# Second attention of a transformer chain: which head of a group a chunk holds, and unsplit operands for the weighting of the values

## Chip, cores, metric

One core of a Trainium2 chip runs the whole program in one launch. The metric is the device time of the program in microseconds (us), median of the timed runs; lower is better. All operands are 32 bit floats.

## Reference

Eight tiles of 128 tokens, `x` of 8 x 128 x 512, go through four attentions over a context of 8 x 128 x 512, each followed by a feed-forward block, with a layer norm before and a residual sum after every block. The change is in the second attention alone:

```python
def _L1_xattn_ref(query, key, value, Wq, Wk, Wv, Wo):      # DIM 512, 32 heads, 8 key/value heads, HEAD_DIM 16
    rep = NUM_HEADS // NUM_KV_HEADS                         # 4 query heads share one key head: a group
    q = (query @ Wq).reshape(b, sq, NUM_HEADS, HEAD_DIM).transpose(0, 2, 1, 3)
    k = (key @ Wk).reshape(b, sk, NUM_KV_HEADS, HEAD_DIM).transpose(0, 2, 1, 3)
    v = (value @ Wv).reshape(b, sk, NUM_KV_HEADS, HEAD_DIM).transpose(0, 2, 1, 3)
    k = jnp.repeat(k, rep, axis=1)
    v = jnp.repeat(v, rep, axis=1)
    probs = jax.nn.softmax(jnp.einsum('bhqd,bhkd->bhqk', q, k) * HEAD_DIM ** (-0.5), axis=-1)
    out = jnp.einsum('bhqk,bhkd->bhqd', probs, v)
    return out.transpose(0, 2, 1, 3).reshape(b, sq, DIM) @ Wo

x = x + _L1_xattn_ref(_layernorm(x, axis=-1), ctx_4096, ctx_4096, L1_xattn_Wq, L1_xattn_Wk, L1_xattn_Wv, L1_xattn_Wo)
```

## The kernel before

The program is a row of stages. The second attention is `attn1_stage`; the stage `norm_stage` inside it normalizes and transposes `x` into the pair `nT`, and the context stands transposed in the pair `cT`. No planner orders anything: each engine has a queue of instructions written out by hand, in program order, and semaphores (`wait_ge`, `then_inc`) tie the queues together.

**Pairs.** Most products are made with split operands: a value is held as a rounded half (`_hi`, written by ScalarE, type fp32r) and the rest (`_lo`, written by VectorE or GpSimd), and `mm3` issues three matmuls, hi x hi, hi x lo and lo x hi.

**Chunks and steps.** The 512 columns of queries are cut into `CHUNKS` = 4 chunks of 128, which are 8 heads of 16. Chunk c holds the heads 8c to 8c+7, that is two whole groups of four. A chunk goes over the 8 token tiles; one tile of one chunk is a *step*, `step(c, b)`, and there are 32. The chunk loop is a `Fori` over the first three chunks, with the last one written out.

**What PE does in a step**, in this order: `score(c, b+1)` for the next tile (two banks j = 0, 1 of four heads each, three matmuls of 512 columns for each on 64 of the 128 rows, the two banks side by side); `turn_o(c, b-1)`, one transpose; `turn_p(c, b)`, eight transposes of the probabilities; `project(...)`, a *piece*: half of a projection of 512 tokens, six matmuls of 512 columns, where `piece_of` names one for this step; `project_out(c, b-1)`, three matmuls of 512 columns; `weigh_v(c, b)`, for each of 8 heads two matmuls: the hi half of the turned probabilities against 32 columns (hi and lo of the values), the lo half against 16.

**Keys.** Four heads of a group share a key head, and their scores come out of one matmul because the keys are laid out in `kM` with four copies, each masked by `head_mask` to one head's rows. As every chunk has other groups, keys are projected and masked again for each chunk: two pieces of 512 tokens, each with a copy `k_raw` (L1052), four masked hi copies on ScalarE (L1055) and four lo ones on VectorE (L1143). `piece_of` and `k_masks_of` deal these out over the steps, so that with the queries' pieces all steps have a piece but the very first and the last chunk's steps t = 3 to 7.

**ScalarE in a step**: `hi_oT(b-1)` (L1068), `exps(b+1, 0)` (four exponentials with row sums, L1063), the hi half of both halves of the turned probabilities (L1078), `hi_q`, `hi_k`, then `exps(b+1, 1)`, and in some steps the hi halves of weights (`hi_w`, `hi_o`). **VectorE**: `row_max(b+1, 0)` and `(b+1, 1)` (L1148), `lo_oT(b-1)`, the lo half of both halves of the turned probabilities (L1171), `lo_q`, `add_y(b-1)`, the reciprocal, `lo_k`, then after the last matmul of `weigh_v` a copy and a sum that put the parts of the output together (L1180, L1182) and the multiplication by the reciprocal (`o_n`, L1185), for which `turn_o` waits. **GpSimd** makes the lo halves of the weights. **SyncE** loads the query/key weights and the output weights of the next chunk when the last ones have been split.

Two waits that the prediction speaks of:

```python
            def weigh_v(c, b):
                pe.wait_ge(s.oT_split, primed(c, NB, b))
                for h in range(HEADS):
                    if h % QUAD == 0:
                        pe.wait_ge(s.pT_split, primed(c, 2 * NB, 2 * b + h // QUAD + 1))
```

Of the kernel before, what the change touches and what calls it, by code (L numbers as in the profile page):

```python
# [21 lines left out]
ALU = mybir.AluOpType  # L22
# [798 lines left out]
def attn1_stage(nc, M, A):  # L821
# [3 lines left out]

# [11 lines left out]
    with ExitStack() as ctx:  # L837
        S = Scope(nc, M, ctx, "a1")
        raw_v = S.sb("raw_v", [P, KC, P])
        raw_qk = S.sb("raw_qk", [P, KC, 2, P])  # L840
        raw_o = S.sb("raw_o", [P, D])
# [4 lines left out]
        def load_qk(sp, c):  # L846
            sp.dma_start(raw_qk[:], A["L1_xattn_Wqk"][bass.ds(c, 1)].rearrange("g p c w n -> (g p) c w n")
                         ).then_inc(s.qk_loaded, 16)

        def load_o(sp, c):  # L850
            sp.dma_start(raw_o[:], A["L1_xattn_Wo"][bass.ds(c, 1)].rearrange("g p n -> (g p) n")).then_inc(s.o_loaded, 16)
# [9 lines left out]
        w_qk = S.pair("w_qk", [P, KC, 2, P])  # L861
        w_o = S.pair("w_o", [P, D])
        v = S.sb("v", [P, NB, P // HD, 2, HD], F32R)
# [8 lines left out]
        pT = S.pair("pT", [P, HEADS, P])  # L872
        o_sum = S.sb("o_sum", [P, HEADS, HD])
# [4 lines left out]
        s.v_val_hi, s.v_split, s.q_hi, s.k_hi, s.scored = S.sems("v_val_hi v_split q_hi k_hi scored")  # L878
        s.max_ready, s.p_turned, s.pT_hi, s.o_made = S.sems("max_ready p_turned pT_hi o_made")
        s.inverted, s.summed, s.o_normed, s.o_turned, s.oT_hi = S.sems("inverted summed o_normed o_turned oT_hi")  # L880
        s.wk_split, s.wq_split, s.o_split, s.exped = S.sems("wk_split wq_split o_split exped", primed=True)
        s.pT_split, s.oT_split, s.q_made, s.k_made = S.sems("pT_split oT_split q_made k_made", primed=True)
        s.q_split, s.k_split, s.y_made, s.y_added = S.sems("q_split k_split y_made y_added", primed=True)
        [s.k_copied] = S.sems("k_copied", primed=True)
# [5 lines left out]
        o_parts = O[:, 0:2 * P].rearrange("p (h w d) -> p h w d", w=2, d=HD)  # L890
        v_flat = v[:].rearrange("p b h w d -> p b (h w d)")
# [14 lines left out]
        def piece_of(c, b):  # L906

            t, k = b % NB, b // NB
            if t in (1, 2):
                return 0, 2 * k + 1, t - 1  # L910
            if t == 0:
                return 1, 2 * k + 1, 1
            if c is LAST:
                return None
            return {3: (1, 2 * k + 2, 0), 4: (1, 2 * k + 2, 1), 5: (0, 2 * k + 2, 0), 6: (0, 2 * k + 2, 1),
                    7: (1, 2 * k + 3, 0)}[t]

        def k_masks_of(c, b):

            t, k = b % NB, b // NB  # L920
            if t in (0, 1):
                return 2 * k + 1, ((0, 1), (2, 3))[t]
            if t in (4, 5) and c is not LAST:
                return 2 * k + 2, ((0, 1), (2, 3))[t - 4]
            return None, ()

        @block.sync
        def _(sp):
            with sp.Fori(1, CHUNKS) as c:

                sp.wait_ge(s.wk_split, primed(c, 1, 0))
                sp.wait_ge(s.wq_split, primed(c, 1, 0))
                load_qk(sp, c)
                sp.wait_ge(s.o_split, primed(c, 1, 0))
                load_o(sp, c)

        @block.tensor
        def _(pe):
            def project(c, w, piece, halves):

                made, read, weights = ((s.q_made, s.q_split, s.wq_split), (s.k_made, s.k_copied, s.wk_split))[w]
                tokens = slice(piece % 2 * HALF, (piece % 2 + 1) * HALF)
                if 0 in halves:
                    pe.wait_ge(weights, primed(c, 1, piece // 2 + 1))
                    pe.wait_ge(read, primed(c, 2, piece))
                for half in halves:
                    for k in (2 * half, 2 * half + 1):
                        last = mm3(pe, (Q_BANK, K_BANK)[w], part(w_qk, slice(None), k, w),
                                   part((M.nT, M.cT)[w], slice(None), k, tokens), k == 0, k == KC - 1)
                if 1 in halves:  # L950
                    last.then_inc(made, 1)

            def score(c, b):
                if b % 4 == 0:
                    piece = b // 4
                    pe.wait_ge(s.q_split, primed(c, 2, piece + 1))
                    pe.wait_ge(s.k_split, primed(c, 2 * QUAD, QUAD * (piece + 1)))
# [6 lines left out]
            def turn_p(c, b):  # L964
                for j in range(2):
                    pe.wait_ge(s.exped, primed(c, NB * HEADS, HEADS * b + QUAD * (j + 1)))
                    pe.wait_ge(s.pT_split, primed(c, 2 * NB, 2 * (b - 1) + j + 1 if b else 0))
# [2008 lines left out]
```

## Time and profile before

| | |
|---|---|
| runs | 2584.59, 2582.6, 2579.75 us; median 2582.6 us |
| profiled execution | 2576.43 us, its span 2574.4 us |
| busy share of the span | PE 86%, PEld (weight loads) 72%, DVE 66%, ACT 47%, POOL 13% |
| mean granted TensorE clock | 0.928 |
| `attn1_stage`, steps | the first weighting of values starts at 991.4 us, the last at 1213.4 us |

Engines: PE = TensorE matmul, PEld = its weight loads (beside PE), DVE = VectorE, ACT = ScalarE, POOL = GpSimd, SP = SyncE. A row of the timeline has start and duration in us, engine, line, operation, out<-in, the form and the count of merged instructions; brackets hold the idle time before it and who ended it. A row of the windows has the stretch, its length, busy us and instruction counts of PE, PEld, DVE, ACT and POOL, then the granted clock, the share of DMA and GB/s. [...] Matmuls are pipelined, so the distance of two starts, not a duration, is what one costs.

### The profile page before, as it was taken

How to read it: one execution, taken by the hardware profiler on the slowest of the kernel's cores; microseconds unless marked ns; L12 is line 12 of the kernel's file. 1: busy time of each engine (PE TensorE's matmuls, PEld its weight loads, DVE VectorE, ACT ScalarE, POOL GpSimd, SP SyncE). 2: the span in 40 equal slices, each digit the busy share in tenths (PEclk: the TensorE clock that was granted, in tenths of full speed). 3: DMA queues.
4: the chain of work that ended last, by engine and by line, in shares of the span. 5: the costliest groups of instructions: out<-in, count | busy, mean ns of one | idle time of the engine just before them, and what ended most of it. 6: DMA issues, size and time to landing. Idle time of an engine off the chain costs nothing. (4 is left out here: it accounts for less than half of the span.)

```text
span 2574.4 us, 35801 instructions
## 1 busy us (share of the span) xinstructions
PE 2222.9 (86%) x12142; PEld 1854.5 (72%) x12142; DVE 1687.6 (66%) x3392; ACT 1207.1 (47%) x3672; POOL 325.6 (13%) x398
## 2 busy tenths in 40 slices
PE   4999999999699989998799999999999598267842
PEld 4888888888578867776679888888888476156621
DVE  6777777777633455777546646556467688885389
ACT  4665656665422226775144435345354326643343
POOL 1222222222100001000001101011010020010000
PEclk9999999999899998998899999999999799688976
DMA  4100111000011100000110001001000310002000
GB/s 148 42 17 26 42 42 42 17 25 1 25 49 49 49 16 21 13 4 1 43 64 18 33 26 34 18 25 33 17 18 1 107 29 1 0 1 78 23 1 33
DMA packets 25569, 79.40 MB, mean 31 GB/s; under 512 B 3393, under 2 KB 9281, under 8 KB 20033
## 3 DMA queue, kind: packets, MB, share of 16 engines
q1 hardware_dynamic: 25408, 77.31, 8.6%
q8 instruction: 95, 1.56, 0.3%
q14 instruction: 66, 0.53, 0.1%
HBM read 75.20 MB, written 2.10 MB: 30 GB/s over the span
## 5 line engine op out<-in xcount | busy, mean ns | idle before, releaser
L57 PE MATMUL banks<-m_nT_hi,a_w_q_hi 128*128 128x256 f32 x512 | 150.1, 293 | 4.8 <-DVE a_w_q_lo L1747 4.8
L519 ACT ACTIVATE a_probs<-a_probs,a_neg_max 128x128 f32<-128x128 f32 x256 | 99.8, 391 | 103.8 <-DVE a_neg_max L630 103.8
L59 PE MATMUL banks<-m_nT_hi,a_w_q_lo 128*128 128x256 f32 x512 | 144.7, 283 | 0.0
L58 PE MATMUL banks<-m_nT_lo,a_w_q_hi 128*128 128x256 f32 x512 | 144.4, 282 | 0.0
L1640 ACT ACTIVATE a_pT_hi<-banks 128x1024 fp32r<-128x1024 f32 x64 | 65.9, 1029 | 142.5 <-PE banks L1511 142.5
L1732 DVE TENSOR_TENSOR a_pT_lo<-banks,a_pT_hi 128x1024 fp32r<-128x1024 f32 x64 | 78.3, 1223 | 69.0 <-ACT a_pT_hi L1640 69.0
L1612 ACT ACTIVATE a_probs<-banks,a_neg_max 128x256 f32<-128x256 f32 x256 | 117.7, 478 | 9.7 <-DVE a_neg_max L1700 9.6
L57 PE MATMUL banks<-a_w_o_hi,a_oT_hi 128*128 128x512 f32 x288 | 117.1, 407 | 2.3 <-DVE a_oT_lo L647 1.4
L57 PE MATMUL banks<-a_w_q_hi,m_nT_hi 128*128 128x512 f32 x256 | 107.9, 422 | 10.9 <-DVE a_w_q_lo L584 9.5
L58 PE MATMUL banks<-a_w_o_lo,a_oT_hi 128*128 128x512 f32 x288 | 115.7, 402 | 0.0
L59 PE MATMUL banks<-a_w_o_hi,a_oT_lo 128*128 128x512 f32 x288 | 115.4, 401 | 0.0
L1650 ACT ACTIVATE a_oT_hi<-banks 128x512 fp32r<-128x512 f32 x64 | 38.3, 598 | 139.4 <-PE banks L59 139.4
L1530 PE MATMUL banks<-a_w_o_hi,a_oT_hi 128*128 128x512 f32 x256 | 101.7, 397 | 2.1 <-ACT a_oT_hi L1650 2.1
L57 PEld LDWEIGHTS banks<-m_nT_hi,a_w_q_hi 128*128 128x128 f32 x512 | 97.7, 191 | 7.8 <-DVE a_w_q_lo L1747 5.1
L1531 PE MATMUL banks<-a_w_o_lo,a_oT_hi 128*128 128x512 f32 x256 | 101.5, 396 | 0.0
L59 PE MATMUL banks<-a_w_q_hi,m_nT_lo 128*128 128x512 f32 x256 | 101.4, 396 | 0.0
L58 PE MATMUL banks<-a_w_q_lo,m_nT_hi 128*128 128x512 f32 x256 | 101.0, 395 | 0.0
L58 PEld LDWEIGHTS banks<-m_nT_lo,a_w_q_hi 128*128 128x128 f32 x512 | 98.0, 191 | 2.7
L57 PE MATMUL banks<-m_nT_hi,f_w_gu_hi 128*128 128x512 f32 x224 | 89.6, 400 | 10.0 <-DVE f_w_gu_lo L797 10.0
L59 PEld LDWEIGHTS banks<-m_nT_hi,a_w_q_lo 128*128 128x128 f32 x512 | 97.6, 191 | 0.0
L1063 ACT ACTIVATE a_probs<-banks,a_neg_max 128x128 f32<-128x128 f32 x256 | 91.2, 383 | 3.0 <-DVE a_neg_max L1148 3.0
L804 DVE TENSOR_TENSOR f_prod<-f_gated,banks 128x512 f32<-128x512 f32 x28 | 19.3, 688 | 111.5 <-PE banks L59 111.5
(461 smaller groups left out, 7421.0 us busy)
## 6 DMA issues: line engine op xcount, KB each, us to landing
a_raw_q<-in_L_xattn_Wq SPq DMA_DIRECT2D x16, 1024.0 KB, 4.9
a_raw_o<-in_L_xattn_Wo SPq DMA_DIRECT2D x16, 1024.0 KB, 5.0
f_raw_gu<-in_L_ffn_Wgu SPq DMA_DIRECT2D x7, 1024.0 KB, 4.9
a_raw_kv<-in_L_xattn_Wkv SPq DMA_DIRECT2D x12, 512.0 KB, 5.6
f_weights<-in_L_ffn_gate_up SPq DMA_DIRECT2D x22, 256.0 KB, 5.9
f_raw_d<-in_L_ffn_Wd SPq DMA_DIRECT2D x7, 512.0 KB, 3.6
f_weights<-in_L_ffn_down SPq DMA_DIRECT2D x11, 256.0 KB, 3.3
m_x<-in_x SPq DMA_DIRECT2D x1, 2048.0 KB, 8.5
```

What stands on the lines that cost most here:

```text
L57: pe.matmul(out, sh, mh, start=first, stop=False)
L58: pe.matmul(out, sh, ml, start=False, stop=False)
L59: return pe.matmul(out, sl, mh, start=False, stop=last)
L519: act.activation(probs[:, h, :], probs[:, h, :], ACT.Exp, bias=neg_max[:, h:h + 1], accum_out=sums[:, h:h + 1]).then_inc(s.exped, 1)
L804: dve.tensor_tensor(prod[:, u % 2, :], gated[:, u % 2, :], U[u % 2], ALU.mult).then_inc(s.multiplied, 1)
L1063: act.activation(probs[:, b % 2, n, :], scores[:, j, h, :], ACT.Exp, bias=neg_max[:, b % 2, n:n + 1], accum_out=sums[:, b % 2, n:n + 1]).t ...
L1530: pe.matmul(Y, oT[0][:, tile_of(h)], w_o[0][:, h], start=h == 0, stop=False)
L1531: pe.matmul(Y, oT[0][:, tile_of(h)], w_o[1][:, h], start=False, stop=False)
L1612: act.activation(probs[:, h, :], scores[:, h, :], ACT.Exp, bias=neg_max[:, h:h + 1], accum_out=sums[:, h:h + 1]).then_inc(s.exped, 1)
L1640: act.activation(pT[0][:], PT, ACT.Copy).then_inc(s.pT_hi, 1)
L1650: act.activation(oT[0][:], O, ACT.Copy).then_inc(s.oT_hi, 1)
L1732: dve.tensor_tensor(pT[1][:], PT, f32(pT[0][:]), ALU.subtract).then_inc(s.pT_split, 1)
```

## The change

- Chunk c now holds head c of each of the 8 groups, so all chunks need the same keys. Keys are projected and masked once: the piece of the first 512 tokens ahead of the steps, the other's masks inside step 0. In chunk order only queries' pieces are left, in steps t = 1, 2 and (not in the last chunk) 5, 6.
- The columns of the weights for a chunk are gathered on the core: all query/key weights are loaded in one transfer and all output weights in eight transfers of 16 partitions, ahead of the steps; four small copies then gather a chunk's query columns. For the first chunk VectorE makes the lo halves of the weights, which GpSimd made before.
- The values and the turned probabilities are no longer split. `weigh_v` has one matmul of 16 columns for each head, both operands plain 32 bit floats. ScalarE copies the low half of the turned probabilities, VectorE the high half. The copy and the sum ahead of `o_n` are gone.

```diff
-        raw_qk = S.sb("raw_qk", [P, KC, 2, P])
-        raw_o = S.sb("raw_o", [P, D])
+        raw_qk = S.sb("raw_qk", [P, CHUNKS, KC, 2, P])
+        raw_o = S.sb("raw_o", [P, CHUNKS, D])
...
             sp.dma_start(raw_v[:], A["L1_xattn_Wv"]).then_inc(s.v_loaded, 16)
-            load_qk(sp, 0)
+            sp.dma_start(raw_qk[:], A["L1_xattn_Wqk"].rearrange("g p c w n -> p g c w n")).then_inc(s.qk_loaded, 16)
             sp.dma_start(head_mask[:], A["head_mask"]).then_inc(s.mask_loaded, 16)
-            load_o(sp, 0)
+            rows = A["L1_xattn_Wo"].rearrange("g p n -> (g p) n").rearrange("(g j d) n -> g d j n", j=CHUNKS, d=HD)
+            for g in range(HEADS):
+                sp.dma_start(raw_o[g * HD:(g + 1) * HD], rows[g]).then_inc(s.o_loaded, 16)
...
             if t in (1, 2):
-                return 0, 2 * k + 1, t - 1
...
+                return 2 * k + 1, t - 1
+            if t in (5, 6) and c is not LAST:
+                return 2 * k + 2, t - 5
+            return None
...
             def score(c, b):
                 if b % 4 == 0:
...
-                    pe.wait_ge(s.k_split, primed(c, 2 * QUAD, QUAD * (piece + 1)))
+                    pe.wait_ge(s.k_split, QUAD if b % NB == 0 else 2 * QUAD)
...
                 for h in range(HEADS):
                     if h % QUAD == 0:
-                        pe.wait_ge(s.pT_split, primed(c, 2 * NB, 2 * b + h // QUAD + 1))
-
-                    first = (c + b // NB) * (4 * HD) + (h // QUAD) * (2 * HD)
-                    pe.matmul(O[:, 2 * h * HD:2 * (h + 1) * HD], pT[0][:, h], v_flat[:, b % NB, bass.ds(first, 2 * HD)],
-                              start=True, stop=False)
-                    last = pe.matmul(O[:, 2 * h * HD:(2 * h + 1) * HD], pT[1][:, h], v_flat[:, b % NB, bass.ds(first, HD)],
-                                     start=False, stop=True)
+                        pe.wait_ge(pT_copied[h // QUAD], primed(c, NB, b + 1))
+
+                    group = slice(h * HD, (h + 1) * HD)
+                    last = pe.matmul(O[:, group], pT[:, h], v[:, b % NB, group], start=True, stop=True)
```

ScalarE in a step:

```diff
                 if steps_on(c, b):
                     exps(c, b + 1, 0)
-                for j in range(2):
-                    act.wait_ge(s.p_turned, nth(c, 2 * NB, 2 * b + j + 1))
-                    act.activation(pT[0][:, QUAD * j:QUAD * (j + 1)], PT[:, j].rearrange("p (h q) -> p h q", q=P),
-                                   ACT.Copy).then_inc(s.pT_hi, 1)
-                if not first and (t == 2 or t == 6 and c is not LAST):
-                    hi_q(c, piece_of(c, b)[1])
-                hi_k(c, *k_masks_of(c, b))
+                act.wait_ge(s.p_turned, nth(c, 2 * NB, 2 * b + 1))
+                act.wait_ge(s.o_made, nth(c, NB, b))
+                act.activation(pT[:, 0:QUAD], PT[:, 0].rearrange("p (h q) -> p h q", q=P),
+                               ACT.Copy).then_inc(s.pT_low_copied, 1)
+                if t == 2 or t == 6 and c is not LAST:
+                    hi_q(c, piece_of(c, b)[0])
+                if first:
+                    hi_k(1)
                 if steps_on(c, b):
                     exps(c, b + 1, 1)
                 if t == 0:
                     hi_o(c, b // NB)
-                if t in (1, 3) and c is not LAST:
-                    hi_w(c, {1: 1, 3: 0}[t], b // NB + 1)
+                if t == 3 and c is not LAST:
+                    hi_wq(c, b // NB + 1)
```

VectorE in a step:

```diff
-                for j in range(2):
-                    dve.wait_ge(s.pT_hi, nth(c, 2 * NB, 2 * b + j + 1))
-                    dve.tensor_tensor(pT[1][:, QUAD * j:QUAD * (j + 1)], PT[:, j].rearrange("p (h q) -> p h q", q=P),
-                                      f32(pT[0][:, QUAD * j:QUAD * (j + 1)]), ALU.subtract).then_inc(s.pT_split, 1)
...
+                dve.wait_ge(s.p_turned, nth(c, 2 * NB, 2 * b + 2))
+                dve.wait_ge(s.o_made, nth(c, NB, b))
+                dve.tensor_copy(pT[:, QUAD:], PT[:, 1].rearrange("p (h q) -> p h q", q=P)).then_inc(s.pT_high_copied, 1)
...
-                lo_k(c, *k_masks_of(c, b))
+                if first:
+                    lo_k(1)
                 dve.wait_ge(s.o_made, nth(c, NB, b + 1))
-                dve.tensor_copy(o_sum[:], o_parts[:, :, 1, :]).then_inc(s.summed, 1)
-                dve.wait_ge(s.summed, nth(c, 2 * NB, 2 * b + 1))
-                dve.tensor_tensor(o_sum[:], o_parts[:, :, 0, :], o_sum[:], ALU.add).then_inc(s.summed, 1)
                 dve.wait_ge(s.inverted, nth(c, NB, b + 1))
-                dve.wait_ge(s.summed, nth(c, 2 * NB, 2 * b + 2))
-                dve.tensor_tensor(o_n[:].rearrange("p (h d) -> p h d", d=HD), o_sum[:],
+                dve.tensor_tensor(o_n[:].rearrange("p (h d) -> p h d", d=HD), O[:, 0:P].rearrange("p (h d) -> p h d", d=HD),
                                   inv_sums[:].unsqueeze(2).to_broadcast([P, HEADS, HD]), ALU.mult).then_inc(s.o_normed, 1)
```

## Rows read from the trace of the kernel before

**Rows 1.** Windows: all steps; the second chunk's; three steps without a piece

```profile
991.40:1213.80 222.40, 207.75 (x1205) 168.07 (x1205) 161.02 (x349) 155.92 (x634) 13.40 (x10) 0.90 0.03 9
...
1049.50:1107.00 57.50, 54.16 (x320) 43.78 (x320) 41.52 (x91) 41.52 (x168) 3.83 (x3) 0.94 0.04 14
...
1188.20:1207.80 19.60, 18.59 (x102) 14.80 (x102) 14.82 (x34) 12.16 (x58) 0.00 (x0) 0.75 0.00 1
```

**Rows 2.** Timeline of one step without a piece, in the last chunk

```profile
1190.07 0.51 PE L57 MATMUL banks<-a_kM_hi,a_qT_hi 64*128 64x512 f32 x2
...
1191.10 1.28 DVE L1148 TENSOR_REDUCE a_neg_max<-banks 128x4 f32<-128x512 f32 x2
...
1191.51 1.91 PE L969 MATMUL banks<-m_ident,a_probs 128*128 128x128 f32 x8
1191.75 0.28 ACT L1068 ACTIVATE a_oT_hi<-banks 128x128 fp32r<-128x128 f32 x1 [2.52 <-PE banks L987]
1191.93 0.36 ACT L1063 ACTIVATE a_probs<-banks,a_neg_max 128x128 f32<-128x128 f32 x1
...
1193.30 1.11 ACT L1078 ACTIVATE a_pT_hi<-banks 128x512 fp32r<-128x512 f32 x2
...
1193.95 1.29 DVE L1171 TENSOR_TENSOR a_pT_lo<-banks,a_pT_hi 128x512 fp32r<-128x512 f32 x2 [1.37 <-ACT a_pT_hi L1078]
...
1194.79 0.25 PE L979 MATMUL banks<-a_v,a_pT_hi 128*128 128x32 f32 x1 [0.16 <-DVE a_pT_lo L1171]
...
1196.64 0.51 PE L57 MATMUL banks<-a_kM_hi,a_qT_hi 64*128 64x512 f32 x2
```

**Rows 3.** Timeline of PE in a step with a piece, second chunk

```profile
1046.07 0.33 PE L987 MATMUL banks<-m_ident,a_o_n 128*128 128x128 f32 x1 [0.20 <-DVE a_o_n L1185]
...
1047.03 0.48 PE L57 MATMUL banks<-c_cT_hi,a_w_qk_hi 128*128 128x512 f32 x1
...
1048.50 0.40 PE L57 MATMUL banks<-a_w_o_hi,a_oT_hi 128*128 128x512 f32 x1
...
1048.97 0.40 PE L59 MATMUL banks<-a_w_o_hi,a_oT_lo 128*128 128x512 f32 x1
```

**Rows 4.** Groups by line: the keys' masked copies, hi and lo

```profile
L1143 DVE SCALAR_TENSOR_TENSOR a_kM_lo<-a_k_raw,a_head_mask,a_kM_hi 128x512 fp32r<-128x512 f32 x32 | 23.0, 764 | 12.0 <-ACT a_kM_hi L1055 12.0
...
L1055 ACT ACTIVATE a_kM_hi<-a_k_raw,a_head_mask 128x512 fp32r<-128x512 f32 x32 | 21.5, 733 | 0.3
```

**Rows 5.** Timeline: weight loads of unsplit matmuls, last stage, eight in the code

```profile
2473.84 1.86 PEld L2649 LDWEIGHTS banks<-f_raw_b,f_xT 128*128 128x128 f32 x16 [1.37 <-issue]
2473.87 2.02 PE L2649 MATMUL banks<-f_raw_b,f_xT 128*128 128x128 f32 x16 [1.21 <-ACT f_xT L2691]
```

**Rows 6.** Timeline of PE at a granted clock of 0.50, last step

```profile
1212.94 0.63 PE L58 MATMUL banks<-a_w_o_lo,a_oT_hi 128*128 128x512 f32 x1
1213.37 0.63 PE L59 MATMUL banks<-a_w_o_hi,a_oT_lo 128*128 128x512 f32 x1
...
1213.87 0.36 PE L981 MATMUL banks<-a_v,a_pT_lo 128*128 128x16 f32 x1
...
1216.85 0.36 PE L981 MATMUL banks<-a_v,a_pT_lo 128*128 128x16 f32 x1
```

**Rows 7.** Timeline ahead of the steps: the weights' load, their first use, output weights

```profile
951.93 0.43 SPq L847 DMA_DIRECT2D a_raw_qk<-in_L_xattn_Wqk  x1
...
973.22 0.40 PE L57 MATMUL banks<-c_cT_hi,a_w_qk_hi 128*128 128x512 f32 x1
...
994.57 0.63 ACT L1041 ACTIVATE a_w_o_hi<-a_raw_o 128x512 fp32r<-128x512 f32 x1
```

**Rows 8.** DMA issues of 2048 KB: KB each, median us to landing

```profile
a_features<-in_ctx SPq DMA_DIRECT2D x1, 2048.0 KB, 10.9
```

**Rows 9.** Windows around transposes of the normalized input, nothing else on PE

```profile
956.00:958.90 2.90, 2.90 (x14) 2.58 (x13) 2.90 (x7) 1.80 (x3) 0.00 (x0) 0.50 0.01 3
958.90:962.00 3.10, 2.50 (x17) 1.67 (x16) 3.10 (x7) 2.74 (x5) 0.00 (x0) 1.00 0.00 0
```

More of the change, by code:

```diff
@@ L937, in _, with q_columns, k_columns, project_k @@
+        def q_columns(w, chunk, c):
+            to_group, from_group = group_columns(w, chunk, 0)
+            return to_group, from_group[:, :, :, bass.ds(HD * c, HD)]
+        def k_columns(w, chunk):
+            to_group, from_group = group_columns(w, chunk, 1)
+            return to_group, from_group[:, :, :, 0:HD]
         @block.tensor
         def _(pe):
-            def project(c, w, piece, halves):
-                made, read, weights = ((s.q_made, s.q_split, s.wq_split), (s.k_made, s.k_copied, s.wk_split))[w]
+            def project_k(piece):
+                pe.wait_ge(s.wk_split, CHUNKS)
+                pe.wait_ge(s.k_copied, piece)
+                for k in range(KC):
+                    last = mm3(pe, K_BANK, part(w_k, slice(None), k),
+                               part(M.cT, slice(None), k, slice(piece * HALF, (piece + 1) * HALF)), k == 0, k == KC - 1)
+                last.then_inc(s.k_made, 1)
+            def project_q(c, piece, halves):
@@ L942, in project @@
                 tokens = slice(piece % 2 * HALF, (piece % 2 + 1) * HALF)
                 if 0 in halves:
-                    pe.wait_ge(weights, primed(c, 1, piece // 2 + 1))
-                    pe.wait_ge(read, primed(c, 2, piece))
+                    pe.wait_ge(s.wq_split, primed(c, CHUNKS, CHUNKS * (piece // 2 + 1)))
+                    pe.wait_ge(s.q_split, primed(c, 2, piece))
                 for half in halves:
                     for k in (2 * half, 2 * half + 1):
-                        last = mm3(pe, (Q_BANK, K_BANK)[w], part(w_qk, slice(None), k, w),
-                                   part((M.nT, M.cT)[w], slice(None), k, tokens), k == 0, k == KC - 1)
+                        last = mm3(pe, Q_BANK, part(w_q, slice(None), k), part(M.nT, slice(None), k, tokens),
+                                   k == 0, k == KC - 1)
@@ L950, in project @@
                 if 1 in halves:
-                    last.then_inc(made, 1)
+                    last.then_inc(s.q_made, 1)
             def score(c, b):
                 if b % 4 == 0:
-                    piece = b // 4
-                    pe.wait_ge(s.q_split, primed(c, 2, piece + 1))
-                    pe.wait_ge(s.k_split, primed(c, 2 * QUAD, QUAD * (piece + 1)))
+                    pe.wait_ge(s.q_split, primed(c, 2, b // 4 + 1))
+                    pe.wait_ge(s.k_split, QUAD if b % NB == 0 else 2 * QUAD)
@@ L1002, in step @@
                 if not first and piece_of(c, b):
-                    w, piece, half = piece_of(c, b)
-                    project(c, w, piece, (half,))
+                    piece, half = piece_of(c, b)
+                    project_q(c, piece, (half,))
                 if not first:
@@ L1137, in lo_q, with lo_k @@
                                          op0=ALU.mult, op1=ALU.subtract).then_inc(s.q_split, 1)
[L1139 to L1142 removed]
+            def lo_k(piece):
+                at = slice(piece * HALF, (piece + 1) * HALF)
+                for j in range(QUAD):
+                    dve.wait_ge(s.k_hi, QUAD * piece + j + 1)
                     dve.scalar_tensor_tensor(out=kM[1][:, j, at], in0=k_raw[:], scalar=head_mask[:, j:j + 1],
```

156 lines of the change are left out of this document (68 added, 88 removed).

## Prediction

> **What bounds it now.** I read the page first: PE is busy for most of the span, but it is a row of stages, so the share says little about one of them. Then the windows over the second attention's steps [rows 1]: from the first weighting at 991.4 us to the last at 1213.4 us lie 31 steps, 222 us, 7.16 us a step; PE is busy nearly throughout, VectorE and ScalarE some 70%. The window of the last chunk's steps without a piece shows that this is not PE's own work: three steps with six 512-column matmuls less each still take 19.6 us, 6.53 a step. So I read one of these steps in the timeline [rows 2]. The reader is to follow one chain through it:
>
> - score to row maximum: 1190.07 to 1191.10, 1.03;
> - row maximum of the first bank, half of 1.28: 0.64, to 1191.74;
> - ScalarE is then taken by `hi_oT` (1191.75), and the first exponential starts at 1191.93: 0.19;
> - four exponentials, to 1193.30: 1.37;
> - hi copy of the low half, until VectorE starts on it at 1193.95: 0.65;
> - lo half, 1.29 / 2 = 0.645;
> - to the first weighting at 1194.79: 0.19;
> - sixteen matmuls, to the next score at 1196.64: 1.85.
>
> Sum 6.57, which is the step. It is a loop through PE, VectorE, ScalarE, VectorE and PE, and PE stands idle inside it, before `project_out` and before `weigh_v`. With a piece, PE's own queue gets as long as the loop or longer, and the key masks lie on ScalarE and VectorE: that makes 7.16 out of 6.57.
>
> **The change, part by part.** *Pieces for keys.* Chunks 1 to 3 lose 6 pieces of 12 matmuls, 72; at the 0.235 between two starts (1048.50 and 1048.97) [rows 3] that is 17 us of PE. It is not a gain by itself: in a step without a piece the loop stays. What it does is to leave 17 of the 31 steps without a piece, 14 with one.
>
> *Masks.* 24 hi copies of 0.733 and 24 lo ones of 0.764 [rows 4] leave ScalarE and VectorE, about 18 us each, with 6 copies `k_raw`. The hi ones stood before `exps(b+1, 1)`, the lo ones before `o_n`. This goes into the step by the loop below, not on top of it.
>
> *Unsplit probabilities.* The low half is copied by ScalarE as before, but nothing of VectorE follows: 0.645 goes from the loop. The high half is copied by VectorE after `lo_oT`, at one half of 1.29, 0.65 (ScalarE's half of 1.11 is the other bound, 0.55); it starts as soon as the transposes and the two row maxima are through, while ScalarE is at its exponentials, and ends before ScalarE's copy. If it lost that cover, each 0.1 us would be 0.1 us of the step.
>
> *Copy and sum ahead of `o_n`.* `turn_o` waited for `o_n`, so `hi_oT` came late and stood in front of the exponentials. Now `o_n` follows the last weighting directly and `turn_o` follows the score without a wait, at 0.8 after the score's start (three pairs of matmuls at 0.235, and 0.1); its transpose takes 0.33 [rows 3] and `hi_oT` 0.28, done at 1.5, ahead of the row maximum's end at 1.67. Of the 0.19 I keep 0.06 (bounds 0 and 0.19).
>
> *Weighting.* Eight matmuls of two unsplit operands. The trace has unsplit matmuls in the last stage: eight in the code are sixteen weight loads and sixteen matmuls, 1.86 us [rows 5], and the sixteen of now take 1.85. So 1.85 stays: nothing won, nothing lost. [...]
>
> *Step without a piece:* 1.03 + 0.64 + 0.06 + 1.37 + 0.65 + 0.19 + 1.85 = 5.79. *Step with a piece,* by PE's queue: 0.8, then from `turn_o` at 1046.07 through transposes, piece and `project_out`, whose last matmul starts at 1048.97, 2.90 + 0.235 [rows 3]: 3.94, and 1.85: 5.79, the same. The copy `hi_q` in two of these steps puts the second four exponentials at 5.8 as well, so nothing is late there by more than 0.1.
>
> *Step 0* now has all four masks of the second half of the tokens: 0.6 + 4 x 0.733 = 3.5 on ScalarE before `exps(1, 1)`. The next score's second bank then waits until 3.75 + 3.5 + 1.37 = 8.6, 2.8 over a step. The four lo copies end before that.
>
> *New waits.* Both copies wait for `o_made(b-1)`; behind them stand the second exponentials (ScalarE) and `add_y` (VectorE). It is the end of the step before, a score and transposes earlier: 0. `score` waits for all masks at tile 4: made in step 0. `hi_wq` waits for the query piece of the step before: 0; its four copies of 128 columns (0.28 each, as `hi_oT` [rows 2]) come after `exps`, GpSimd's lo halves have two steps before PE needs them.
>
> *Loads.* 3.3 MB in eleven issues instead of four ahead of the steps, none in the chunk loop. The query/key weights, 2 MB, are issued at 951.93 and first used by PE at 973.22 [rows 7]; the slowest 2 MB load of the trace needs 10.9 us [rows 8]. The output weights are 1 MB behind it and wanted at 994.57. Hidden, with some 10 us to spare; the gathering copies (16 of about 0.28, eight on each engine) run beside the value projection, which ends at 973.22. If the load came later than that, each us would be a us. 0.
>
> *Sum at full clock:* 31 x 5.79 + 2.8 = 182 against 222: 40 us less.
>
> *The clock.* The steps without a piece ran at a granted clock of 0.75, the second chunk at 0.94 [rows 1]. At 0.50 a 512-column matmul costs 0.43 instead of 0.235, and a weighting 2.98 / 14 = 0.213 instead of 0.116 [rows 6]; eight transposes take 1.91 [rows 2]. A step wholly at half clock would be 8.1 by the loop without a piece (score 0.6 longer, weighting 1.6 longer, 0.1) and 1.4 + 1.9 + 9 x 0.43 + 3.4 = 10.6 with one: 9.2 in the mean, 289 in all. With 17 steps at 0.75 and 14 at 0.94, the mean clock is 0.84, a third of the time at half. If each such stretch cost its full share: 1 / (0.67/182 + 0.33/289) = 207, a toll of 25. If it fell where PE waits anyhow, 0: that is what the three steps at 0.75 show, 6.53 each against 6.57 by the chain. The new loop has less idle time for it, so I take the middle, 13.
>
> [...]
>
> So 182 + 13 = 195, 27 us less. The profiled execution took 2576.4 (span 2574.4 and 2.0 around it), which gives 2549; the median of the runs lies 6.2 above it, so 2555.
>
> **Rivals.**
> *No toll.* The clock's low stretches fall into the waits, as in the three steps. Then 40 us less: 2543. For it: those steps. Against: PE's idle time in a step shrinks by the 0.8 us that the loop loses.
> *Half clock wins (other side).* With the pieces for keys gone PE has less to do, the clock stays low over weighting and score, and the steps are long because of it. At 9.2 us for a step at half clock against 5.88 at full, the gain is used up when 49% of the time is at half clock, a mean of 0.76; at 0.65 the steps take 246, 2606. For it: 0.75 in the steps that all come to resemble. Against: there it cost nothing, and 14 steps keep their piece.
> [...]
> *The loop is not what I think.* If PE's queue alone set the steps, 17 us of key matmuls and waits of some 0.3 a step would go: about 25 less, 2558, inside the forecast.
>
> **Numbers.** A gain of 20 to 33 as forecast 0.62; no toll or nearly, 33 to 45, 0.22; a low clock that leaves 0 to 20, 0.08, or makes it slower, 0.03; four loads or a late load, 0.03; other 0.02. Two in ten out: 2538 to 2572. A difference of 0.2% (5 us) is about what a measurement of this kernel can tell: faster 0.92, same 0.03, slower 0.05.
>
> **What would show it.** In the profile after: a step of 5.8 us from score to score, with the exponentials 0.1 after the first row maximum and the weighting 0.2 after ScalarE's copy; sixteen records at 0.116 for eight weightings; from the first weighting to the last some 195; a first step near 8.6; a mean clock of about 0.84 there. Wrong would be: more than sixteen weight loads, steps over 6.5 at full clock (another link in the loop), steps longer than 6.5 only in stretches of 0.50 (a larger toll), or an idle PE before the first projection of keys (the loads).

## The result and the profile after

The changed kernel takes 2555.74 us (median of 4 runs, 2553.54 to 2556.54) against 2581.8 of before (4 runs, 2579.75 to 2584.59): a ratio of 0.9897, 95% interval 0.988 to 0.9914, which is 22 to 31 us less. The forecast was 2555, 27 less. The profiled executions differ by less: 2576.43 before and 2556.54 after.

The windows of after: the steps from first to last weighting, answering to [rows 1]; step 0; and the last chunk's steps without a piece.

```profile
core 0: us, PE busy (x) PEld busy (x) DVE busy (x) ACT busy (x) POOL busy (x), PEclk, DMA share, GB/s
990.80:1192.00 201.20, 191.23 (x1133) 157.57 (x1133) 109.38 (x232) 122.81 (x578) 10.18 (x16) 0.85 0.00 1
986.70:1000.40 13.70, 13.41 (x48) 10.80 (x47) 7.49 (x13) 10.77 (x44) 1.27 (x1) 0.50 0.01 1
1173.30:1192.00 18.70, 17.51 (x96) 15.00 (x97) 10.21 (x22) 9.46 (x46) 0.00 (x0) 0.71 0.01 1
```

The reader is to see three things: the 31 steps shrank from 222.0 to 201.2; VectorE lost a third of its work (161.02 to 109.38) and ScalarE a fifth (155.92 to 122.81); and the granted clock fell from 0.90 to 0.85. Step 0 ran at 0.50 up to 1000.4; the next weighting starts at 1001.35. In windows of 1 us from 1100 to 1160 the clock of after is 1.00 (full) or 0.50 (half) in 55 of 60 and between the two in five, so a mean over a longer stretch is read here as a share of time at half.

A step without a piece in the timeline of after, answering to [rows 2]:

```profile
1059.77 0.51 PE L57 MATMUL banks<-a_kM_hi,a_qT_hi 64*128 64x512 f32 x2
1060.78 1.29 DVE L1137 TENSOR_REDUCE a_neg_max<-banks 128x4 f32<-128x512 f32 x2 [0.61 <-PE banks L59]
1061.05 0.28 ACT L1059 ACTIVATE a_oT_hi<-banks 128x128 fp32r<-128x128 f32 x1 [1.49 <-PE banks L971]
1061.51 0.37 ACT L1054 ACTIVATE a_probs<-banks,a_neg_max 128x128 f32<-128x128 f32 x1 [0.18 <-DVE a_neg_max L1137]
1062.18 0.68 DVE L1160 COPY a_pT<-banks 128x512 f32<-128x512 f32 x1
1062.89 0.61 ACT L1069 ACTIVATE a_pT<-banks 128x512 f32<-128x512 f32 x1
1063.55 1.99 PEld L966 LDWEIGHTS banks<-a_v,a_pT 128*128 128x128 f32 x16 [0.70 <-ACT a_pT L1069]
1065.58 0.80 PE L57 MATMUL banks<-a_kM_hi,a_qT_hi 64*128 64x512 f32 x2
```

From score to score 5.81. `hi_oT` now ends at 1061.33, before the row maximum of the first bank, so the exponentials start 0.08 after that maximum. VectorE copies the high half while ScalarE is at its exponentials. The weighting waits for ScalarE's copy alone, and eight heads are sixteen loads.

The distances from one weighting's first load to the next one's, all 31 in order, in us:

```
10.59 5.82 5.79 5.66 7.26 5.82 5.80 5.65 | 8.79 5.81 5.80 6.48 7.27 5.83 5.78 5.66
 8.80 5.83 5.78 6.69 9.68 5.81 5.80 5.65 | 7.27 5.86 5.82 5.72 7.00 6.27 5.43
```

Nineteen of them lie between 5.65 and 5.86; the last one has no score in it; eleven are longer, 10.59 for step 0 and up to 9.68 behind it. One of the long ones on PE: its weighting begins at full clock and ends at half (0.98 from 1114.99 to 1116.5, 0.50 behind that; 2.31 where 1.85 is usual), and the score and the transposes behind it take the half clock's time (0.80 and 1.91 where 0.51 and 1.04 are usual), though PE waits for nothing there. The last row is cut off where the window of the view ends, so it counts fifteen of sixteen.

```profile
1114.99 2.31 PE L966 MATMUL banks<-a_v,a_pT 128*128 128x16 f32 x16 [0.26 <-ACT a_pT L1069]
1117.23 0.80 PE L57 MATMUL banks<-a_kM_hi,a_qT_hi 64*128 64x512 f32 x2
1119.08 1.91 PE L956 MATMUL banks<-m_ident,a_probs 128*128 128x128 f32 x8
1122.07 3.21 PE L966 MATMUL banks<-a_v,a_pT 128*128 128x16 f32 x15
```

The loads stayed hidden. SyncE's queue in after and PE's first matmul with key weights, answering to [rows 7]:

```profile
952.02 1.54 SPq L841 DMA_DIRECT2D a_raw_qk<-in_L_xattn_Wqk  x1
...
973.29 0.40 PE L57 MATMUL banks<-c_cT_hi,a_w_k_hi 128*128 128x512 f32 x1
```

It was 973.22 before.

### The profile page after: what moved, and what is told of

The parts are those of the page before. It is cut to its first block and busy times, and to the rows that moved or that the text cites. A ratio compares the mean times of both kernels' runs of the same rounds, so it can differ in the third digit from the quotient of the medians.

```text
span 2554.5 us, 35442 instructions
## 1 busy us (share of the span) xinstructions
PE 2209.1 (86%) x12070; PEld 1845.2 (72%) x12070; DVE 1634.7 (64%) x3278; ACT 1173.0 (46%) x3622; POOL 319.3 (13%) x402
## 5 line engine op out<-in xcount | busy, mean ns | idle before, releaser
L57 PE MATMUL banks<-m_nT_hi,a_w_q_hi 128*128 128x256 f32 (+1 forms) x544 | 166.2, 305 | 4.9 <-DVE a_w_q_lo L1734 4.8
L59 PE MATMUL banks<-m_nT_hi,a_w_q_lo 128*128 128x256 f32 (+1 forms) x544 | 158.5, 291 | 0.0
L58 PE MATMUL banks<-m_nT_lo,a_w_q_hi 128*128 128x256 f32 (+1 forms) x544 | 158.4, 291 | 0.0
L57 PEld LDWEIGHTS banks<-m_nT_hi,a_w_q_hi 128*128 128x128 f32 x544 | 105.2, 193 | 9.0 <-DVE a_w_q_lo L1734 5.1
L58 PEld LDWEIGHTS banks<-m_nT_lo,a_w_q_hi 128*128 128x128 f32 x544 | 105.3, 193 | 3.7
L59 PEld LDWEIGHTS banks<-m_nT_hi,a_w_q_lo 128*128 128x128 f32 x544 | 104.4, 192 | 1.8
```

What stands on the lines that cost most here:

```text
L57: pe.matmul(out, sh, mh, start=first, stop=False)
L58: pe.matmul(out, sh, ml, start=False, stop=False)
L59: return pe.matmul(out, sl, mh, start=False, stop=last)
```

## The experiments

Theory: the loop PE, VectorE, ScalarE, PE sets the step, and the change gains by making that loop shorter; what is missing to the 182 us at full clock is the clock's toll. First rival: PE's removed key matmuls and its waits are what was gained, the loop is not. Second rival: the missing part is not the clock. Ratios are to before, timed beside each kernel; "steps" is the stretch from the first weighting to the last in the profile, "clock" the mean granted clock in it. The parts around the steps differ between profiles though their code does not: with the code of after ahead of the steps the first weighting starts between 988.0 and 990.8 us, and behind the last one the 14 profiles have 1356.2 to 1368.9. So the column "steps" says more of the loop than a difference of a few us in the time.

| kernel | ratio | 95% interval | steps, us | clock |
|---|---|---|---|---|
| before | 1 | | 222.0 | 0.90 |
| after | 0.9897 | 0.988 to 0.9914 | 201.2 | 0.85 |
| unsplit_only | 0.9903 | 0.9889 to 0.9918 | 199.3 | 0.93 |
| keys_once_split | 0.9973 | 0.9962 to 0.9984 | 217.9 | 0.81 |
| filler | 0.9844 | 0.9832 to 0.9857 | 184.6 | 0.98 |
| half_piece | 0.9869 | 0.9851 to 0.9887 | 197.7 | 0.80 |
| high_first | 0.980 | 0.9784 to 0.9816 | 175.2 | 0.95 |
| filler_late_on | 0.986 | 0.9843 to 0.9876 | 187.4 | 0.98 |
| rounded_filler | 0.9766 | 0.975 to 0.9781 | 166.7 | 0.97 |
| quarters | 0.9774 | 0.9759 to 0.9789 | 165.6 | 0.99 |
| keys_once_split_filler | 0.999 | 0.9981 to 1.0 | 214.8 | 0.89 |
| unsplit_high_first | 0.9868 | 0.9849 to 0.9887 | 196.1 | 0.94 |
| quarters_only | 0.978 | 0.9762 to 0.9798 | 169.4 | 0.95 |
| filler_start | 0.9818 | 0.9799 to 0.9837 | 184.4 | 0.98 |

**One part alone: unsplit operands.** On the kernel before, its chunks and keys left as they are (shown is `weigh_v`; the two copies, `o_n` and plain `pT` and `v` are as in the change):

```diff
-                    first = (c + b // NB) * (4 * HD) + (h // QUAD) * (2 * HD)
-                    pe.matmul(O[:, 2 * h * HD:2 * (h + 1) * HD], pT[0][:, h], v_flat[:, b % NB, bass.ds(first, 2 * HD)],
-                              start=True, stop=False)
-                    last = pe.matmul(O[:, 2 * h * HD:(2 * h + 1) * HD], pT[1][:, h], v_flat[:, b % NB, bass.ds(first, HD)],
-                                     start=False, stop=True)
+                    first = (c + b // NB) * (2 * HD) + (h // QUAD) * HD
+                    last = pe.matmul(O[:, h * HD:(h + 1) * HD], pT[:, h], v[:, b % NB, bass.ds(first, HD)],
+                                     start=True, stop=True)
```

> The kernel before with one part of the change alone: probabilities and values unsplit, copied by ScalarE (low half) and VectorE (high half), no copy and sum ahead of o_n; chunks, keys, masks, loads as before. Theory (the loop through PE, VectorE and ScalarE sets the step; it loses 0.645 + some 0.1): steps without masks fall to about 5.8, steps with two masks, whose hi copies (1.47, with k_raw 2.1) stand before the second exponentials, to 6.1 to 6.9; nearly all steps have a piece, so the clock stays at about 0.93 and its toll near 8 us. 16 x 5.8 + 15 x 6.4 + 8 = 197 from first weighting to last against 222: 20 us faster (15 to 25), 2562. Rival (PE's queue sets the step and its removed key matmuls are what was won): those matmuls are still there, at most the waits go, 0 to 9 us faster.

**The other part alone: keys once.** The kernel after with `pT`, `v` and `weigh_v` split as before.

> The kernel after with the other part alone: chunk c holds head c of every group and keys are projected and masked once, but probabilities and values are split as before (two engines one behind the other, 16 matmuls, copy and sum ahead of o_n). Theory: the loop is that of before, 6.5 to 6.6 in every step whatever PE has to do, 31 x 6.55 = 203 + 2.8 to 5 in step 0 = 206 to 208 against 222; its idle time takes up most of the low clock: 8 to 16 us faster, 2568 to 2575, and PE idle inside each step. Rival (PE's removed work is what was won): 72 matmuls less, at least 17 us faster, up to the whole 26.

The windows of the two over their steps, `unsplit_only` first:

```profile
990.00:1189.30 199.30, 193.78 (x1204) 162.79 (x1204) 125.34 (x256) 141.70 (x602) 13.69 (x10) 0.93 0.03 10
```

```profile
990.90:1208.80 217.90, 201.96 (x1132) 164.64 (x1133) 144.54 (x325) 137.35 (x610) 10.55 (x16) 0.81 0.00 1
```

Unsplit operands alone give 25 us (ratio 0.9903), with all the key matmuls still on PE. Keys once alone give 7, where the first rival wanted 17 or more. The first rival is out: the loop is what was gained. But `keys_once_split` also missed the theory's 206: its steps took 217.9 at a clock of 0.81. And added to the unsplit operands, keys once bring next to nothing: 0.9903 and 0.9897 have overlapping intervals, and in the profiles the steps of after are 1.9 longer than those of `unsplit_only`, at 0.85 instead of 0.93.

**PE work that nobody reads.** After, with the gap of a missing piece filled:

```diff
                     project_q(c, piece, (half,))
+                elif b > 2:
+                    for k in range(2):
+                        mm3(pe, K_BANK, part(w_k, slice(None), k), part(M.cT, slice(None), k, slice(0, HALF)),
+                            k == 0, k == 1)
```

> The kernel after with PE work that nobody reads: in the 17 steps without a piece (t = 3, 4, 7 and 0, last chunk 3 to 7) six 512-column matmuls of the key weights and the context into the bank that the keys no longer use, where a piece would stand. Theory (the shortfall against 182 us at full clock is the clock's toll): PE's queue is 5.79 with a piece, no longer than the loop, so the 24 us of added work cost nothing, the granted clock rises from 0.85 to above 0.95 and steps of 6.3 to 8.8 vanish: 185 to 190 instead of 201 from first weighting to last, 11 to 16 us faster than after (ratio to before about 0.984). Rival (the clock is not what makes the long steps): the time of after, or up to 24 us more (ratio 0.990 to 0.999).

Windows of `filler`: all steps, and those from step 1 on.

```profile
989.30:1173.90 184.60, 184.19 (x1235) 158.13 (x1235) 108.55 (x232) 123.11 (x578) 10.24 (x16) 0.98 0.00 1
999.70:1173.90 174.20, 173.79 (x1196) 149.14 (x1195) 102.45 (x221) 114.74 (x546) 8.96 (x15) 1.00 0.00 1
```

With 102 matmuls more (24 us of PE) the kernel is 14 us faster than after, at 0.9844 where 0.984 was expected. The clock is 1.00 from step 1 to the last, and 29 of the 30 distances there lie between 5.81 and 5.88 (the last, with no score left, is 5.33). This is the second rival's end: the full-clock steps are no shorter than those of after, only the long ones are gone, and 201.2 - 184.6 = 16.6 us of after is the clock's toll (behind step 0, which is at half clock in both). In after PE's waits between 1001 and 1170 us are 0.4 at most, and its clock swings between 1.00 and 0.50 all the same (0.88 in the mean there). That the waits are what makes it swing is not shown here.

**Half of each piece.**

```diff
-                    for k in (2 * half, 2 * half + 1):
+                    for k in (3 * half,):
```

> The kernel after with half of each query piece left out (the queries are summed over half of the embedding): three matmuls instead of six in 14 steps, 42 less, 10 us of PE at full clock. Theory (loop): no step's chain gets shorter, full-clock steps stay 5.7 to 5.85, the granted clock falls below 0.85, and the time is that of after within 5 us, rather more than less. Rival (PE's queue sets the steps): 10 us or more faster than after (ratio to before 0.986 or less).

7 us faster than after, so the time missed the theory's bound. In the profile the steps are 3.5 shorter, and the first weighting comes 4.0 earlier (986.8 for 990.8): the first projection of queries, ahead of the steps, is halved by this edit too, which I had not counted. Its six matmuls less are 1.4 us at 0.235; another 2.3 were there before them (the first matmul with key weights at 970.95 for 973.29). And 5.6 lie behind the last weighting (1356.9 for 1362.5), in code that is the same. Full-clock steps are 5.66 to 5.84 as in after, and the clock fell to 0.80, both as the theory had it; the 3.5 is not the first rival's 10.

**The high half first.** One line of after:

```diff
-                for h in range(HEADS):
+                for h in (4, 5, 6, 7, 0, 1, 2, 3):
```

> The kernel after with one line changed: the weighting takes heads 4 to 7 first (their probabilities are VectorE's copy, ready early) and heads 0 to 3 behind them. Theory (in a step without a piece the loop through ScalarE's copy of the low half sets the step; with a piece PE's queue of 5.79 does): the eight loads of the high half, 0.93, leave the loop; steps without a piece fall from 5.8 to about 4.9 at full clock, steps with one stay at 5.7 to 5.8, the share of the low clock grows: 17 x 0.9 = 15 less a toll, 5 to 13 us faster than after (ratio to before 0.985 to 0.988). Rival (the steps have another bound): no step under 5.6, the time of after.

```profile
1028.37 0.50 PE L57 MATMUL banks<-a_kM_hi,a_qT_hi 64*128 64x512 f32 x2
1029.38 1.29 DVE L1137 TENSOR_REDUCE a_neg_max<-banks 128x4 f32<-128x512 f32 x2 [0.60 <-PE banks L59]
1030.58 0.28 DVE L1142 TENSOR_TENSOR a_oT_lo<-banks,a_oT_hi 128x128 fp32r<-128x128 f32 x1
1030.92 0.50 PE L57 MATMUL banks<-a_w_o_hi,a_oT_hi 128*128 128x512 f32 x1 [0.44 <-DVE a_oT_lo L1142]
1031.49 0.61 ACT L1069 ACTIVATE a_pT<-banks 128x512 f32<-128x512 f32 x1
1031.72 0.51 PE L966 MATMUL banks<-a_v,a_pT 128*128 128x16 f32 x4
```

This is a step without a piece in the timeline of `high_first`. The weighting starts 0.23 after the beginning of ScalarE's copy, not at its end, and the step is 5.13; steps with a piece stay at 5.82, as expected. That it is 5.13 and not 4.9 has another link: `lo_oT` (L1142) stands behind both row maxima on VectorE, and `project_out`, ahead of the weighting, waits for it. The total is 25 us better than after, twice the most that I expected: 17 steps that are 0.5 to 0.7 shorter make some 10 of it, and for the rest the clock did not fall further but rose, to 0.95. Why it rose is not shown: PE's waits in the steps are nearly what they were (see the last section).

**Two copies ahead of `o_n`**, where the copy and the sum of before stood, on `filler`:

```diff
+                for i in range(2):
+                    dve.tensor_copy(o_pad[:, i], O[:, 0:P]).then_inc(s.padded, 1)
+                dve.wait_ge(s.padded, nth(c, 2 * NB, 2 * b + 2))
                 dve.wait_ge(s.inverted, nth(c, NB, b + 1))
```

> The kernel filler (all steps at full clock, 5.82) with two copies of 128 x 128 on VectorE, read by nobody, between the last weighting and o_n, as the copy and the sum of before stood there. It shows what their removal was worth; the prediction kept 0.06 of a step, between 0 and 0.19. By the chain o_n ends some 0.6 later, at 1.0 to 1.1 after the score's start, so turn_o, at 0.9 now, starts 0.2 to 0.3 later, and all of PE's queue and ScalarE's first copy behind it: steps of 6.0 to 6.1, 6 to 9 us slower than filler (ratio to before 0.987 to 0.988). Rival (hidden ahead of the row maximum, as I reckoned): 0 to 2 us.

```profile
1018.09 0.50 PE L57 MATMUL banks<-a_kM_hi,a_qT_hi 64*128 64x512 f32 x2
1018.20 0.49 DVE L1175 COPY a_o_pad<-banks 128x128 f32<-128x128 f32 x2 [0.89 <-PE banks L967]
1019.06 0.33 PE L972 MATMUL banks<-m_ident,a_o_n 128*128 128x128 f32 x1
1019.82 0.37 ACT L1059 ACTIVATE a_probs<-banks,a_neg_max 128x128 f32<-128x128 f32 x1
```

The steps are 5.89 instead of 5.82, 2.8 us in the whole stretch (187.4 against 184.6); the expectation of 0.2 to 0.3 a step was wrong, and the rival's 0 to 2 us were a little low. But the run does not price the loop's link. In the timeline of `filler_late_on` above `turn_o` starts 0.97 after the score, against 0.90 in `filler`, and PE's queue, full otherwise (0.2 us of waits between 1001 and 1170), passes that on; the exponentials start 1.73 after the score in both. Nor is it the cost of before: the two copies take 0.49 together, and `o_n` ends 0.92 after the score, in before never under 1.12 between 1001 and 1170 us. What the removal was worth in the loop is read from the two steps shown: the exponentials start 1.86 after the score in before [rows 2] and 1.74 in after, 0.12 less, where the prediction took 0.13 (0.19 less the 0.06 that it kept).

**The price of the weighting.** `filler` with `pT` and `v` of type fp32r:

```diff
-        v = S.sb("v", [P, NB, P])
+        v = S.sb("v", [P, NB, P], F32R)
...
-        pT = S.sb("pT", [P, HEADS, P])
+        pT = S.sb("pT", [P, HEADS, P], F32R)
```

> The kernel filler with turned probabilities and values rounded to the matmul's short form (both tiles of type fp32r), so that each head has one load and one matmul: the weighting's values lose their low halves. It prices the weighting link. Theory: 8 loads at 0.116 less on the loop and in PE's queue alike, steps of 5.82 - 0.93 = 4.9, 31 x 0.93 = 29 us faster than filler (ratio to before about 0.973). Rival (something else lies just under 5.8, ScalarE or VectorE): steps of 5.3 to 5.7, under 15 us.

Grouped by line over 1001 to 1150 us, the weight loads of `rounded_filler` (the first fence) and of `filler` (the second), columns count, busy us and mean ns:

```profile
L966 PEld LDWEIGHTS banks<-a_v,a_pT 128*128 128x128 f32 x231 | 30.2, 191 | 2.6
```

```profile
L966 PEld LDWEIGHTS banks<-a_v,a_pT 128*128 128x128 f32 x406 | 49.3, 192 | 2.3
```

One load for a head instead of two; twelve of the steps fall to 4.91 to 4.93, 0.9 less, the expected size. Most of the others stop at 5.15 to 5.64, where the next score's second bank waits for ScalarE's second four exponentials (behind `hi_q` in the steps of 5.64; in the one from 1005.57 that bank starts 0.59 after the first), and in the last chunk at 5.3, where the statistics that go with `add_y` (0.69) stand ahead of `o_n` on VectorE: 20 us in all, between theory and rival.

**A version from the theory.** The high half first, and the pieces of six matmuls dealt out as quarters of three over seven steps of eight (`quarters` adds three matmuls that nobody reads in the steps without one, `quarters_only` doesn't):

```diff
-            if t in (1, 2):
-                return 2 * k + 1, t - 1
-            if t in (5, 6) and c is not LAST:
-                return 2 * k + 2, t - 5
+            if b == 0:
+                return 1, (0, 1)
+            if t in (0, 1, 2):
+                return 2 * k + 1, (t + 1,)
+            if t in (4, 5, 6) and c is not LAST:
+                return 2 * k + 2, {4: (0,), 5: (1,), 6: (2, 3)}[t]
+            if t == 7 and c is not LAST:
+                return 2 * k + 3, (0,)
             return None
```

> A version made from the theory: the high half weighted first, so that the loop is some 4.9 without it, and query pieces dealt out in quarters of three 512-column matmuls over 8 steps of a chunk's 8 but one, so that PE's queue is 0.8 + 2.0 + 0.7 + 0.235 - ... = 5.1 in nearly every step; the six steps without a quarter (t = 3, last chunk 3 to 7) get three matmuls that nobody reads. Theory: 31 x 5.1 + 5 for step 0 = 163 from first weighting to last at full clock, with a toll of 0 to 15: 23 to 38 us faster than after (ratio to before 0.975 to 0.981). Rival (PE's lower load lets the clock fall in most steps): the toll eats it, 0.984 to 0.990.

> The kernel quarters without the matmuls that nobody reads (six steps, three each): a version that does only the reference's work. Theory: those steps become bound by the loop with the high half first, 5.15, as they were; a wait of PE of 0.4 in them lets the clock fall there at most: within 5 us of quarters (ratio to before 0.976 to 0.981). Rival (they carried the clock): back towards high_first or slower, 0.982.

Most steps of `quarters` are 5.13 to 5.18, 5.8 the one with two quarters, at a clock of 0.99: 0.9774. `quarters_only`, which does the reference's work alone, is at 0.978; it lost 3.8 us in the steps to the clock (0.95). Both have part of step 0's queries ahead of the first weighting, which starts later for it (991.9 and 993.1 us), so the last weighting is the better comparison: it starts at 1157.5 and 1162.5, in `high_first` at 1164.4. Both beat the two kernels of the case, by 57 to 58 us on before and some 30 on after; against the one line of `high_first` their lead is at the edge of what these intervals tell.

**Filling the split loop.** `keys_once_split` with the same six matmuls as `filler`.

> The kernel keys_once_split (keys once, weighting split as before) with the six unused matmuls of filler in its 17 steps without a piece. It gave 7 us against before where I had reckoned 8 to 16, with 217.9 us from first weighting to last instead of 206. Theory (its loop is 6.5 to 6.6 and the rest is the low clock): all steps at 6.5 to 6.6, some 203 + 3 to 4 for step 0 = 206, 10 to 12 us faster than keys_once_split (ratio to before 0.992 to 0.994), and still 22 us behind filler, the worth of the unsplit loop at one clock. Rival (PE's queue sets its steps): the added 24 us make it slower.

Windows of `keys_once_split_filler`: a step at full clock and the next one.

```profile
1037.90:1044.30 6.40, 6.14 (x41) 4.90 (x41) 4.86 (x12) 4.56 (x23) 0.00 (x0) 1.00 0.00 1
1044.30:1051.50 7.20, 7.20 (x39) 6.11 (x40) 4.72 (x11) 4.52 (x23) 0.00 (x0) 0.76 0.00 0
```

This expectation failed. At full clock the split loop is 6.4 to 6.5, as the theory says, but the filler did not hold the clock: steps of full clock and steps of up to 7.3 with a stretch of 0.50 in them come mixed (0.76 in the second window), and the steps take 214.8. The time is even some 4 us above `keys_once_split`, while its steps are 3.1 shorter; in the profile that is lost ahead of the first weighting (2.0 us) and behind the last one (1368.9 us to the end of the span, against 1362.5), in code that is the same in both. I have no cause for that.

**What keys once are worth when the clock stays up.** `unsplit_only` with the line of `high_first`.

> The kernel unsplit_only (keys projected and masked for every chunk) with the high half weighted first, as in high_first. Against high_first (ratio 0.980) it shows what keys once are worth when the clock stays up; in the change itself unsplit_only was no slower (0.9903) than the whole (0.9897). Theory: 26 steps with a piece stay at 5.82 by PE's queue, some of them longer by masks, the five without one fall to 5.15, and the low clock goes as in high_first: 26 x 5.9 + 5 x 5.15 + 4 = 183 against 199 of unsplit_only and 175 of high_first: ratio 0.983 to 0.986, so keys once are worth 8 to 15 us there. Rival (keys once are worth nothing at any clock): 0.980.

```profile
1047.54 1.33 ACT L1052 ACTIVATE a_kM_hi<-a_k_raw,a_head_mask 128x512 fp32r<-128x512 f32 x2
1048.78 0.35 ACT L1060 ACTIVATE a_probs<-banks,a_neg_max 128x128 f32<-128x128 f32 x1
1049.12 0.50 PE L57 MATMUL banks<-a_kM_hi,a_qT_hi 64*128 64x512 f32 x1
1050.32 0.49 PE L57 MATMUL banks<-a_kM_hi,a_qT_hi 64*128 64x512 f32 x1 [0.25 <-ACT a_probs L1060]
```

The timeline of `unsplit_high_first`, a step with masks: the second four exponentials wait for two masks, and the next score's second bank waits for them, 1.20 after the first bank; in the step of after shown above both lie within 0.51. The step is 7.0 at a clock of 1.00, and its neighbour 6.1, against 5.82. In three of these places the clock fell as well (steps of 8.6 at 0.80). So masks cost some 1.5 for a half chunk at full clock. With keys once (`high_first`) the steps are 20.9 us shorter and the kernel 18 faster (0.9868 to 0.980), more than the 8 to 15 expected. Not all of it is masks: eleven steps that lose a piece for keys fall from 5.82 to 5.13 or 5.15 where PE's queue had set them, 7.5 us together, and the rest is the masks and the clock in the steps around them. Keys once are worth that if the clock stays, and nothing if it pays for them.

**Step 0.** `filler` with unused matmuls after the first score and after the first weighting:

```diff
             score(0, 0)
+            warm(PT[:, 0, :], 3)
             pe.wait_ge(s.v_copied, 2)
             step(0, 0, first=True)
+            warm(Y, 2)
```

> The kernel filler with nine more unused matmuls after the first score, where PE waits 2.4 us for the first exponentials, and six after the first weighting. It tells whether step 0, 10.4 where the prediction had 8.6, is long because of its half clock. Theory: step 0 at full clock, 7.5 to 8.7 from its weighting to the next, and some 2 to 5 us less in all (ratio to before 0.982 to 0.9836). Rival (ScalarE's masks alone make it): step 0 stays above 10, the time of filler.

```profile
989.81 3.23 PE L966 MATMUL banks<-a_v,a_pT 128*128 128x16 f32 x16 [0.55 <-ACT a_pT L1079]
992.88 0.77 PE L57 MATMUL banks<-c_cT_hi,a_w_k_hi 128*128 128x512 f32 x1
...
995.71 0.80 PE L57 MATMUL banks<-a_kM_hi,a_qT_hi 64*128 64x512 f32 x2
```

Step 0 stayed at 10.3, so the expectation failed. (The time, 0.9818, is what was expected, but not for that reason: the steps take 184.4 against 184.6 of `filler`, and the intervals of the two overlap.) The run does not decide for the rival either: the clock was up before step 0 and fell again at 990.2, in the weighting itself, and the six matmuls behind it, at half clock, held the next score back until 995.71, though ScalarE was through with its exponentials some 1.5 us earlier. What the clock costs step 0 can be read in parts. From the second bank of the next score to the next weighting after takes 6.2 us (995.16 to 1001.35), at half clock until 1000.4. From the same score `filler_start` takes 4.4 (995.71 to 1000.09), its clock up from 997.0, and `quarters`, at full clock and with three matmuls less, 3.2 (994.46 to 997.66). So an estimate from these rows is that some 2 us of step 0 are its clock; the other 3 that it is longer than a usual step are then the masks.

## Why the prediction was right

The direction and the mechanism were right; two terms were too small, and that the time came out to 1 us is in part luck.

*The loop.* 5.79 was forecast for steps with and without a piece; at full clock they measure 5.65 to 5.88, and 5.82 in nearly all steps of `filler`. Link by link in the step shown: 1.01 (forecast 1.03), 0.73 (0.70), 1.38 (1.37), 0.66 (0.84: the weighting starts 0.05 behind ScalarE's copy, not 0.19), 2.03 (1.85, the end of this weighting being at half clock). *Unsplit probabilities* and *o_n*: the 0.645 has gone from the loop, and of the 0.19 ahead of the exponentials 0.08 is left where 0.06 was taken. *Weighting:* sixteen loads, nothing won or lost; `rounded_filler` shows what the second load costs, 0.9 a step. *Loads and new waits:* 0, as taken.

*The sum at full clock.* 182 was forecast; `filler`, which has no low clock but at its beginning, has 184.6. The difference is mostly step 0: 8.6 forecast, 10.4 there and 10.59 in after. The forecast had the masks' delay about right: the second bank of the next score started 9.1 after the first score (995.16 against 986.02) instead of 8.6. It left out that the rest of that score, the transposes and most of the piece that follow ran at half clock.

*The clock.* This is the step that was mis-sized: 13 taken between bounds of 0 and 25, 16.6 measured. The mean clock of 0.84 was right (0.85). The middle between the bounds was a choice without a row behind it, and the runs put the toll at two thirds of the upper one. That fits with PE's waits, only 8.0 us between 1001 and 1170 for the low clock to fall into, but no run here varies them alone. Nor does any vary the transposes of the steps; in [rows 9] the clock went from 0.50 to 1.00 while PE did nothing but transposes.

Together the steps took 201.2 instead of 195, a gain of 20.8 where 27 was forecast. That the median was hit all the same is luck: I added the 6.2 by which the profiled execution of before lay under the median, and that of after lies 0.8 above its own. In the profiles the gain is 19.9, in the medians 26.1; the interval, 22 to 31, holds the forecast 27.

*The rivals.* "No toll" is out (16.6). "Half clock wins" was at work, but at 0.85 it stayed above the break-even of 0.76. The four loads that share a chance of 0.03 are out: the weightings of after have sixteen for eight heads, two each. "PE's queue alone sets the steps" would have given nearly the same time, so only the experiments could separate it: `unsplit_only` keeps PE's key matmuls and has 25 of the 26 us.

What the prediction did not see is how little one half of the change does. Of the masks I wrote that they go into the step by the loop, of the *pieces for keys* that they are no gain by themselves, and left it there. The two together do cost, 18 to 21 us in the pair of runs with the high half first, 7.5 of them in steps that the pieces alone lengthen; but with the key pieces off PE the clock is 0.85 instead of 0.93 (after against `unsplit_only`), and that gave it all back.

## What to carry to other kernels

Find the loop that closes over the engines and price its links; here work taken off an engine that is not on it was worth only what it did to the links and to the clock (keys once, 17 us less on PE, gave 7 us alone and next to nothing beside the unsplit operands). Where the granted clock of a stretch is below 1.00, put idle matmuls into the gaps as a probe: if the clock then stays up, what comes back is its toll (16.6 us in `filler`, at 0.98; in the split loop it did not stay up, 0.89, and nothing came back). An edit that lets PE start earlier (here one line, the half that is ready first) can win it without the idle work: it did on after (0.85 to 0.95) and hardly on `unsplit_only` (0.93 to 0.94).

## What was not expected of the hardware

102 more matmuls that nobody reads made the kernel 14 us faster. No full-clock step got shorter by them (5.81 to 5.88 against 5.65 to 5.86); it is the clock (0.85 to 0.98). The same matmuls in the split loop did not hold the clock (0.89 in the steps). PE's waits do not sort the kernels either: between 1001 and 1170 us after waited 8.0 us in 23 waits at 0.86, `high_first` 7.5 in 18 at 0.97, and the filled split loop 4.6 in 18 at 0.91, where the clocks are those of their steps from step 1 on. What in PE's activity decides was not settled here.
